# Graph layers over edge lists: scores and sums one block further behind the gathers, hidden rows recomputed instead of stored, the maps begun in the head, and the self-weight matrices on GpSimd

## The diff under test

- `scores`, `onehot` and `aggregate` work on block n-3 in place of n-2, and all that follows (gates, update, second normalisation, projection) one step later too.
- The normalised rows h and their transpose are no longer written to memory and read back. ScalarE makes the rows anew from x in each step (`hidden_rows`), splits them in two fp16 parts, and TensorE transposes these in `attended`.
- The maps of block 0 begin without waiting for the head's last terms; `self_terms` and `most_column` come in step 1. The table's stores are the only ones left in the head. VectorE normalises 4 of every 8 tiles there in place of 6, ScalarE the other 4.
- The two matrices that weigh a tile's own rows (`own_weights`) are made by GpSimd, not by VectorE.
- The half of a row tile that holds the diagonal is read first.
- The orders within a step differ. VectorE: `select` comes ahead of the step's last `ones_of` and of `onehot`. TensorE: `differences` ahead of the third `codes`, `expand` ahead of `projected`. ScalarE: the second and third `nonzeros` ahead of more of the small work, `attended_columns` behind the third one. The store of layer 1's rows comes ahead of the loads of the last two halves.

```diff
-BY_DVE = 6
+BY_DVE = 4
...
-        R = sb("R", [P, 8, 256])
-        X1, XT, HS, HT = [[R[:, i, :], R[:, j, :]] for i, j in ((0, 1), (5, 2), (6, 3), (7, 4))]
+        R = sb("R", [P, 7, 256])
+        XT = [R[:, i, :] for i in (0, 4, 5, 6)]
+        HS = [R[:, i, :] for i in (1, 2, 3)]
...
-        HH = sb("HH", [P, 2, 256], f16)
+        HR = [sb(f"HR{b}", [P, 2, 256], f16) for b in range(2)]
...
-        ht_d = nc.dram_tensor("h_columns", [P, N], f32).ap()
-        h_d = nc.dram_tensor("h_rows", [P, NT, F], f32).ap()
...
+        def side(h):
+            return h % 2 ^ h // NT
...
-                    sp.wait_ge(p_ht, k + 1)
-                    sp.dma_start(ht_d[:, k * 512:(k + 1) * 512], hTq[k % 4][:, :]).then_inc(p_htout[k % 4], 16)
-                    if k % 2:
-                        q = k // 2
-                        sp.dma_start(h_d[:, q * 8:(q + 1) * 8, :], H[:, q * 8:(q + 1) * 8, :]).then_inc(p_hout, 16)
-                    if k > 0:
-                        sp.wait_ge(p_ev, k)
+                    sp.wait_ge(p_ev, k + 1)
+                    if k == 0:
                         sp.wait_ge(p_one, 2)
-                        sp.dma_start(tab_t[:, 4 * k - 4:4 * k, :], WG[:, 4 * k - 4:4 * k, :]).then_inc(p_tab, 16)
-                sp.wait_ge(p_ev, 16)
-                sp.dma_start(tab_t[:, 60:64, :], WG[:, 60:64, :]).then_inc(p_tab, 16)
-                sp.wait_ge(p_hout, 128)
-                for b in range(4):
-                    sp.wait_ge(p_htout[b], 64)
+                    sp.dma_start(tab_t[:, 4 * k:4 * k + 4, :], WG[:, 4 * k:4 * k + 4, :]).then_inc(p_tab, 16)
 
                 def rows_load(q):
-                    u = q % 2
-                    wait(sp, d_upd, 4 * (q - 1))
-                    wait(sp, g_hl, q - 1)
+                    wait(sp, d_upd, 4 * (q - 3))
                     if q == 0:
                         sp.wait_ge(p_gw, 3)
                         sp.wait_ge(p_wa, 1)
-                    sp.dma_start(XT[u].rearrange("p (t f) -> p t f", f=F), xb[:, 2 * q:2 * q + 2, :]).then_inc(r_in[u], 16)
-                    sp.dma_start(HS[u].rearrange("p (t f) -> p t f", f=F), h_d[:, 2 * q:2 * q + 2, :]).then_inc(r_in[u], 16)
-                    sp.dma_start(HT[u], ht_d[:, q * 256:(q + 1) * 256]).then_inc(r_in[u], 16)
+                    sp.dma_start(XT[q % 4].rearrange("p (t f) -> p t f", f=F), xb[:, 2 * q:2 * q + 2, :]).then_inc(
+                        r_in[q % 4], 16)
...
-                    for h in (4 * n + 4, 4 * n + 5, 4 * n + 6):
+                    for h in (4 * n + 4, 4 * n + 5):
                         if h < 2 * NT:
                             x_load(h)
                     if 0 <= n - 2 < NS:
                         rows_load(n - 2)
-                    if 4 * n + 7 < 2 * NT:
-                        x_load(4 * n + 7)
-                    if 0 <= n - 5 < NS:
-                        g_store(n - 5)
+                    if 0 <= n - 6 < NS:
+                        g_store(n - 6)
+                    for h in (4 * n + 6, 4 * n + 7):
+                        if h < 2 * NT:
+                            x_load(h)
...
+                def own_weights(q):
+                    if q == 0:
+                        pool.wait_ge(p_exp, 1)
+                    pool.wait_ge(a_dg, q + 1)
+                    wait(pool, ag_pe, q - 1)
+                    for u in range(2):
+                        t = 2 * q + u
+                        ins = nc.gpsimd.tensor_scalar(SD[q % 2][:, u, :], ident[:, :], WS[:, t:t + 1], DG[:, t:t + 1],
+                                                      ALU.mult, ALU.mult)
+                    ins.then_inc(g_sd, 1)
+
                 def hidden_low(q):
                     pool.wait_ge(a_hh, q + 1)
-                    nc.gpsimd.tensor_tensor(HH[:, 1, :], HT[q % 2], HH[:, 0, :], ALU.subtract).then_inc(g_hl, 1)
+                    nc.gpsimd.tensor_tensor(HR[q % 2][:, 1, :], HS[q % 3], HR[q % 2][:, 0, :], ALU.subtract).then_inc(g_hl, 1)
 
                 for n in range(SLOTS_N):
                     if n < NS:
                         own_columns(2 * n)
                     if 0 <= n - 3 < NS:
+                        own_weights(n - 3)
                         hidden_low(n - 3)
-                    if 0 <= n - 4 < NS:
-                        deviation_2(n - 4)
+                    if 0 <= n - 5 < NS:
+                        deviation_2(n - 5)
...
-                    if n == 0:
-                        act.wait_ge(p_hout, 128)
...
+                def hidden_rows(q):
+                    act.wait_ge(r_in[q % 4], (q // 4 + 1) * 16)
+                    wait(act, d_upd, 4 * (q - 2))
+                    if q == 0:
+                        act.wait_ge(p_gw, 3)
+                    for t in range(2):
+                        at = slice(t * F, (t + 1) * F)
+                        ins = nc.scalar.activation(HS[q % 3][:, at], XT[q % 4][:, at], ACT.Relu,
+                                                   bias=nmx[:, 2 * q + t:2 * q + t + 1], scale=rsx[:, 2 * q + t:2 * q + t + 1])
+                    ins.then_inc(a_h1, 1)
+                    act.wait_ge(a_h1, q + 1)
+                    wait(act, t_pe, q - 1)
+                    nc.scalar.activation(HR[q % 2][:, 0, :], HS[q % 3], ACT.Copy).then_inc(a_hh, 1)
...
-                    if 0 <= n - 4 < NS:
-                        candidate(n - 4)
+                    if 0 <= n - 5 < NS:
+                        candidate(n - 5)
+                    if n < NS:
+                        nonzeros(4 * n + 1)
+                    if n == 1:
+                        act.wait_ge(p_self, 6)
+                        nc.scalar.activation(WS[:, :], z0, ACT.Exp).then_inc(p_exp, 1)
                     if 0 <= n - 1 < NS:
                         offsets(n - 1)
                     if 0 <= n - 3 < NS:
-                        hidden_high(n - 3)
-                        attended_high(n - 3)
-                    if n < NS:
-                        nonzeros(4 * n + 1)
-                    if 0 <= n - 3 < NS:
-                        gate_bias(n - 3)
+                        hidden_rows(n - 3)
+                    if 0 <= n - 4 < NS:
+                        attended_high(n - 4)
                     if 0 <= n - 1 < NS:
                         row_steps(n - 1)
-                    if 0 <= n - 3 < NS:
-                        attended_columns(n - 3)
-                    if 0 <= n - 5 < NS:
-                        normed_columns(n - 5)
+                    if 0 <= n - 4 < NS:
+                        gate_bias(n - 4)
                     if n < NS:
                         nonzeros(4 * n + 2)
-                    if 0 <= n - 2 < NS:
-                        edge_weights(n - 2)
+                    if 0 <= n - 4 < NS:
+                        attended_columns(n - 4)
+                    if 0 <= n - 6 < NS:
+                        normed_columns(n - 6)
+                    if 0 <= n - 4 < NS:
+                        gate_values(n - 4)
                     if 0 <= n - 3 < NS:
-                        gate_values(n - 3)
-                    if 0 <= n - 5 < NS:
-                        rows_out(n - 5)
+                        edge_weights(n - 3)
+                    if 0 <= n - 6 < NS:
+                        rows_out(n - 6)
...
-                    if q == 0:
-                        dve.wait_ge(p_exp, 1)
-                        dve.wait_ge(p_hout, 128)
-                    dve.wait_ge(a_dg, q + 1)
-                    for u in range(2):
-                        t = 2 * q + u
-                        nc.vector.tensor_scalar(SD[q % 2][:, u, :], ident[:, :], WS[:, t:t + 1], DG[:, t:t + 1], ALU.mult,
-                                                ALU.mult)
...
+                def self_terms():
+                    dve.wait_ge(p_ev, 16)
...
+                    if n == 1:
+                        self_terms()
                     if n < NS:
                         ones_of(4 * n + 1)
-                    if 0 <= n - 3 < NS:
-                        attended_scale(n - 3)
-                    if 0 <= n - 5 < NS:
-                        normed(n - 5)
-                    if 0 <= n - 3 < NS:
-                        attended_low(n - 3)
+                    if 0 <= n - 4 < NS:
+                        attended_scale(n - 4)
+                    if 0 <= n - 6 < NS:
+                        normed(n - 6)
+                    if 0 <= n - 4 < NS:
+                        attended_low(n - 4)
                     if n < NS:
                         ones_of(4 * n + 2)
                     if 0 <= n - 1 < NS:
                         compare(n - 1)
-                    if 0 <= n - 2 < NS:
-                        scores(n - 2)
-                    if 0 <= n - 4 < NS:
-                        update(n - 4)
+                    if 0 <= n - 3 < NS:
+                        scores(n - 3)
+                    if 0 <= n - 5 < NS:
+                        update(n - 5)
+                    if 0 <= n - 1 < NS:
+                        select(n - 1)
```

(142 more changed lines are left out.)

20 lines of the change are left out of this document (removed).

## The program it belongs to

```python
# x: (8192, 128); adj: (8192, 8192) of 0 and 1, symmetric, ones on the diagonal, about 5 entries in a row
h = jnp.maximum(_layernorm(x, axis=-1), 0.0)
# layer 0: graph attention, then a GRU cell
Wh = h @ W
src = Wh @ a[:F_out]
dst = Wh @ a[F_out:]
e = jax.nn.leaky_relu(src + dst.T, ALPHA)
att = jax.nn.softmax(jnp.where(adj > 0, e, NEG_INF), axis=1)
h_prime = att @ Wh
gi = h_prime @ w_ih.T + b_ih
gh = h @ w_hh.T + b_hh
...
n = jnp.tanh(i_n + r * h_n)
x = x + (1.0 - z) * n + z * h
# layer 1: a sum over the neighbours
h = jnp.maximum(_layernorm(x, axis=-1), 0.0)
x = x + jnp.matmul(adj_matrix, h @ W1.T + b1)
```

## Baseline

| | |
|---|---|
| median of 3 runs | 1499.06 us (1497.16 to 1504.25) |
| profiled execution | 1498.6 us, span 1495.6 us |
| DVE busy | 1073.8 us, 72% |
| POOL (GpSimd) busy | 886.2 us, 59% |
| PE busy | 849.3 us, 57% |
| ACT busy | 637.6 us, 43% |
| DMA | 417.94 MB, mean 279 GB/s |

### One profiled run, no edit

One profiled execution on the slowest core, in us unless ns is written; L12 is line 12 of the kernel. 1 busy time (PEld: TensorE's weight loads), 2 busy tenths in 40 slices (PEclk: granted clock), 3 DMA queues, 4 the chain that ended last, 5 costly groups with the idle time before them and its releaser, 6 DMA issues.

```text
span 1495.6 us, 16011 instructions
## 1 busy us (share of the span) xinstructions
PE 849.3 (57%) x4366; PEld 576.0 (39%) x4427; DVE 1073.8 (72%) x3658; ACT 637.6 (43%) x754; POOL 886.2 (59%) x818
## 2 busy tenths in 40 slices
PE   2655677676666766677566755774533343333333
PEld 2522344334433443344333433444333333333333
DVE  8357788888888888878888988785555555565554
ACT  2474455365454553545536545442232232222221
POOL 6215655665566456655665566555277777777774
PEclk8777788778887888788887898887655555555555
DMA  9989888988887898888897898852266666666663
GB/s 376 324 361 373 304 312 312 354 305 328 339 328 285 312 338 337 294 309 320 312 341 274 334 359 321 293 183 51 100 215 231 232 230 231 229 230 219 233 232 117
DMA packets 85535, 417.94 MB, mean 279 GB/s; under 512 B 16577, under 2 KB 50626, under 8 KB 64962
## 3 DMA queue, kind: packets, MB, share of 16 engines
q1 hardware_dynamic: 63810, 373.81, 64.5%
q0 software_dynamic: 20480, 42.48, 12.4%
q10 hardware_dynamic: 1152, 0.59, 0.1%
HBM read 395.74 MB, written 21.07 MB: 279 GB/s over the span
## 4 chain that ended last, share of the span: by engine, by line
DVE 26%; PE 23%; issue 20%; POOL 17%; DMA 13%; ACT 1%; SPq 0%; DVEq 0%; ACTq 0%
POOL H L420 15%; PE ACC L1178 10%; DMA H<-projected_rows,IDX 8%; PE ACC L1062 5%; DVE Y L675 4%; DVE H L935 4%; DVE H L802 3%; DMA h_columns<-ATF 3%; PE ACC L1090 2%; DVE KS L683 2%; PE GP L1122 1%; POOL H L468 1%; PE GP L1125 1%; DVE EQ L759 1%; DVE PR L763 1%
## 5 line engine op out<-in xcount | busy, mean ns | idle before, releaser
L420 POOL DMA_INDIRECT H<-projected_rows,IDX x320 | 443.0, 1384 | 244.7 <-DVE IE L770 157.0
L468 POOL DMA_INDIRECT H<-layer_rows,IDX x320 | 307.2, 960 | 104.8 <-issue 104.5
L1062 PE MATMUL ACC<-Y,DW 128*128 128x512 fp8e4 x768 | 274.0, 522 | 156.7 <-DVE KS L683 92.9
L519 ACT ACTIVATE H<-X 128x4096 uint8<-128x4096 uint32 x96 | 347.6, 3621 | 10.2 <-DMA h_rows<-H 5.6
L1178 PE MATMUL ACC<-H 128*128 128x128 f32 x640 | 158.3, 434 | 254.3 <-issue 188.0
L1178 PEld LDWEIGHTS ACC<-H 128*128 128x128 f32 x640 | 141.3, 329 | 271.2 <-issue 221.5
L622 ACT ACTIVATE H<-X 128x4096 uint8<-128x4096 uint32 x32 | 115.7, 3617 | 283.5 <-DMA X<-in_adj_dram 283.5
L675 DVE TENSOR_SCALAR Y<-X 128x4096 fp8e4<-128x4096 f32 x96 | 219.4, 2289 | 8.2 <-DMA X<-in_adj_dram 8.2
L1062 PEld LDWEIGHTS ACC<-Y,DW 128*128 128x128 bf16 x768 | 88.5, 124 | 289.2 <-DVE KS L683 99.0
L427 POOL TENSOR_TENSOR few<-few 128x2 f32<-128x2 f32 x32 | 52.1, 1627 | 179.3 <-DVE few L852 179.3
L943 DVE TENSOR_TENSOR H<-ACC,WG 128x128 f32<-128x128 f32 x64 | 18.7, 292 | 186.4 <-PE ACC L1178 186.4
(11 more groups left out here) (183 smaller groups left out, 1417.5 us busy)
## 6 DMA issues: line engine op xcount, KB each, us to landing
X<-in_adj_dram SPq DMA_DIRECT2D x160, 2048.0 KB, 9.6
H<-projected_rows,IDX POOLq DMA_INDIRECT x320
H<-layer_rows,IDX POOLq DMA_INDIRECT x320, 5.2
projected_rows<-WG SPq DMA_DIRECT2D x16, 262.0 KB, 8.7
H<-in_xb_dram SPq DMA_DIRECT2D x8, 512.0 KB, 8.1
h_columns<-ATF SPq DMA_DIRECT2D x16, 256.0 KB, 8.8
h_rows<-H SPq DMA_DIRECT2D x8, 512.0 KB, 8.6
R<-in_xb_dram SPq DMA_DIRECT2D x32, 128.0 KB, 7.2
```

What stands on the lines that cost most here:

```text
L420: nc.gpsimd.indirect_dma_start(GB[q % 3][:, e, :], None, tab_d, bass.IndirectOffsetOnAxis(ap=IDX[:, 2 * KT5 * q + e:2 * KT5 * q + e + 1], ...
L468: nc.gpsimd.indirect_dma_start(GR[t % 6][:, e, :], None, g_d, bass.IndirectOffsetOnAxis(ap=IDX[:, KT5 * t + e:KT5 * t + e + 1], axis=0)).t ...
L519: nc.scalar.activation(J8, Xu[h % 4], ACT.Sign, accum_out=NZ[:, h:h + 1]).then_inc(a_nz, 1)
L1062: ins = nc.tensor.matmul(V[u], DW[:, 8 * d + k, :], half_row[:, k * GROUPS:(k + 1) * GROUPS], start=(d == 0 and k == 0), stop=False, skip_ ...
```

## Forecast, written ahead of the run

The prediction took a loop through VectorE's selection and GpSimd's gather to set the pace, with TensorE's lists the longer wait after the change: 1499 - 30 + 50, a little less if partly hidden, gives 1514 us, range 1440 to 1545.

## Timing with the edit

New time over old: 1.0343, so slower.

The changed kernel is slower: 1551.69 us median (1546.75 to 1554.06), against 1499.77 us for the kernel before on the same chip; the ratio is 1.0343 (95% interval 1.0322 to 1.0365). It moves less (401.19 MB in place of 417.94), and VectorE is busy for less of the time (69% in place of 72%).

What follows compares the result with a forecast made beforehand.

Steps and rivals of the forecast that it cites:

- a few microseconds off: In the sum: a little less than the added terms if TensorE's path to the expanded lists is partly hidden, giving 1514 us.
- The head: Before the loop: without the waits behind the stores of h, the next matrix loads go out at about 50 us, minus 30.
- The gather's wait goes, a longer one comes: In the loop: VectorE's 2.9 us a step for gathered rows goes, and a longer wait for TensorE's expanded lists replaces it.
- The loop's sum: A pair of steps becomes 34.4 + 29.1 = 63.5 us, about 3.3 more, or 50 us over some 15 pairs.
- the path in the step with four maps: TensorE's path from the second map's end to the expanded lists, put at 14.5 us, against 13.7 before.
- The drain: After the loop: drain and tail keep their lengths, since the last block's chain is the same.
- The strongest way to the other side: TensorE reaches the lists before VectorE asks; with the head's gain, near 1425 us; faster by over 0.5% given 0.38.

## Looking back

### Why the prediction was right in direction and wrong in size

**The cause.** The change is slower because of the order of work within a step, not because of what it moves between engines or memory. With the selection ahead of VectorE's last map and its one-hots, and with ScalarE's copy of the attended columns (which TensorE's gates need) behind its third count of a step, VectorE stood idle for TensorE's expanded lists (the product `expand`, which `select` reads), 120.6 us in 19 steps of the middle of the loop (12.5 us in 20 steps before). With the selection alone put back behind them, the changed kernel took 1495.5 us; with ScalarE's copy of the attended columns alone put back ahead of its third count, 1490.56 us; with both, 1454.42 us, against 1506.21 us for the kernel before on the chip of these three runs. And the new order alone, given to the kernel before, made it 1.036 times as long (1561.76 us). The loop of 31 steps shows the same: 923.75 us before, 981.29 in the changed kernel, 987.82 with the new order alone, 886.46 with both moves put back in the changed kernel.

**The step that failed.** The forecast was 1514 us: a head 30 us shorter, a loop 50 us longer, an end of the same length, and a few microseconds off. The mechanism of the loop was right; three terms were mis-sized, all to the same side, the head most of all. The head gained 16.8 us and not 30, the drain (from the last block's first gather to the tail) took 8.0 us more where nothing was put, and the loop grew by 57.5 us and not 50.

**The gather's wait goes, a longer one comes: right.** The prediction said that VectorE's wait for gathered rows (2.9 us a step) would be exchanged for a longer one for the lists, since 2.3 us of map and 2.7 us of one-hots no longer covered TensorE's path. The wait for the rows did disappear, and the one for the lists became 6.3 us a step. Steps alternate between four mapped halves and two. The path from the second map's end to the lists was put at 14.5 us in the step with four maps and 11.4 in the other; the trace has 15.7 (543.64 to 559.29) and 11.3 (514.78 to 526.05).

**The loop's sum: close, in part by luck.** A pair of steps was put at 63.5 us, 3.3 more than before. Over the whole loop it took 63.3 (981.29 / 15.5), but that mean holds the lighter steps at the loop's two ends. In the 28 steps between the first two and the last, counted from selection to selection, a pair took 64.6 us (141.34 to 1045.19) where it had been 60.2 (165.34 to 1007.86): 4.4 more, or 61.3 us in all. The first two steps then came out 7.2 us shorter (50.9 us for 58.1), as the first of them has no scores to work on yet, and the last one 3.4 us longer. Together that is the 57.5 us of the loop, nearer to the forecast than its pair was.

**Why the path in the step with four maps was put 1.2 us too short.** TensorE's four groups of gate products took 3.7 us there (553.35 to 557.01 on the chain) and 1.95 us in the step with two maps. The windows of the changed kernel show it (start and end, length, then busy us of TensorE, its weight loads, VectorE, ScalarE and GpSimd, TensorE's granted clock as a share of full speed, the share of the DMA engines and GB/s):

```profile
519.00:524.00 5.00, 4.94 (x35) 3.24 (x35) 1.40 (x7) 2.39 (x5) 1.13 (x2) 0.94 0.54 223
549.00:553.30 4.30, 1.00 (x5) 0.27 (x3) 2.72 (x12) 4.30 (x4) 1.11 (x2) 1.00 0.95 398
553.30:557.20 3.90, 3.85 (x15) 2.24 (x15) 0.00 (x0) 0.41 (x2) 0.00 (x0) 0.56 0.02 6
```

The engine's own busy time comes first: 1.00 of 4.30 us while it waited for the columns; then the granted clock fell to 0.56 for the gates, most of it at 1.2 GHz, where the stretch in the other step had 0.94. The Trainium skill's page "TensorE: Matmul & The Clock Gate" (What's actually happening) says that the array runs at half rate after idling and that activity releases it; the trace agrees, with 0.96 against 0.49 us for a group of three. So the wait ahead of TensorE was paid for a second time in slower products. With the copy alone put back ahead of the count, the four groups took 1.95 us in each of the 19 steps read from 300 to 900 us (in the changed kernel 3.4 to 3.7 us in seven of nine steps with four maps), and VectorE's wait in a step with four maps fell by 4.0 us (7.40 to 3.40), more than the 3.35 us that TensorE had idled.

**The head: the term that was off most.** Minus 30 us was forecast from the time at which the next loads of the matrix go out, 79.44 us before and about 50 without the stores of h. They went out at 54.78 us. But the first gather came only 16.8 us earlier (92.20 for 108.97). VectorE's fifth map began 13.4 us after the issue, where it had begun 7.4 us after it before (86.89); why the load took longer is not shown. And 2.5 us of the head's terms (77.37 to 79.92) now stand between the fifth map and the sixth. The gain should have been read at the first gather, and not at the issue.

**The drain: a term of nothing that was 8 us.** The last block's chain was said to keep its length. From the last block's gather to the tail it took 53.4 us in place of 45.4. The one-hots of that block began 26.7 us after its first gather (1073.49 to 1100.18), where it had been 18.3 (1032.72 to 1051.05). First the kernel before, then the changed one:

```profile
1051.05 2.65 DVE L802 TENSOR_SCALAR H<-IOT,IE,WE 128x128 f32<-128x128 f32 x10
...
1100.18 2.66 DVE L799 TENSOR_SCALAR H<-IOT,IE,WE 128x128 f32<-128x128 f32 x10 [1.57 <-ACT WE L537]
```

With one block more of distance, another step's one-hots and gates go ahead of it on engines that have no maps left to do. With the new order alone, and no further distance, the drain was 46.6 us; in every kernel with the distance and the rest of the change it was 52.0 to 56.6 us. The distance by itself was not run.

**The sum.** 1495.6 - 16.8 + 57.5 + 8.0 + 0.6 for the tail is 1544.9, and the span measured was 1545.0. The forecast had 1499 - 30 + 50, and then took off a few microseconds more for a path that might be partly hidden; nothing of it was gained. That the change would be slower was given only an even chance. The strongest way to the other side that was named, 1425 us with the lists ready in time, was the right picture of what the order had taken, though too low: with both moves put back the kernel took 1454.42 us.

### What to carry to other kernels

When a wait is taken out of an in-order engine's loop, look up in the trace which other waits had ended just before it and what work had covered them; moving that work behind the next wait can give back more than was won. In a software pipeline, put the independent work (here a map and the one-hots) ahead of the point where the engine must wait, and put a short copy that feeds another engine ahead of a long count that feeds nobody soon. Read a gain in a head where the work that it serves begins, and add the extra step of a deeper pipeline to the drain, where no other work covers it.

### What the runs showed of the hardware

- VectorE began nothing in the 7.40 us ahead of its selection at 559.33, though the map behind it (561.54) needed nothing of the lists and ran without idle time as soon as the selection was done. The Trainium skill's page "TensorE: Matmul & The Clock Gate" (the table at its head) calls the queues of ScalarE, VectorE and GpSimd strictly first in, first out; the trace agrees, and with the selection moved behind the map and the one-hots the wait for the lists fell from 120.6 to 2.8 us.
- 16.75 MB less to move (417.94 to 401.19) did not make the loop faster by itself. The changed kernel moved 289 GB/s from 300 to 900 us, against 320 before and 322 with both moves put back: the transfers followed the engines.
- TensorE's clock can fall within a step: it was granted 1.00 from 549.00 to 553.30 us, where TensorE was busy for 1.00 of 4.30 us, and 0.56 from 553.30 to 557.20. The same four groups of gate products took 3.7 us there and 1.95 us in the step before.
